# Weighted sum of gathered rows: the weights go into diagonal stationary tiles instead of into the rows

## What was changed

ScalarE no longer touches the fetched rows. For every row it writes a 128x128 tile, the identity times the token's weight, into a new tile `diag` with room for 4 parts, and waits only for the weights and for TensorE to be done with the part that used the room before. TensorE waits itself for the gathers to land and multiplies the diagonal tile with the unscaled row. To make room in SBUF, the scratch for the descriptors of GpSimd's DMAs goes from its default of 16384 bytes of each partition to 8192.

```diff
+    DIAGS = 4
...
+        diag = sb("diag", [P, DIAGS, KP, P])
...
                 for n in range(CH * PARTS):      # ScalarE
                     (t, h), part = chunk(b, n // PARTS), n % PARTS
                     act.wait_ge(S["f_weights"], b * 2 + (t + 1))
-                    act.wait_ge(arrived[n % RING], near_until(b, n))
-                    for k in range(near_rows(b, n)):
+                    value = b * (PARTS * CH) + (n + 1 - DIAGS)
+                    if not (isinstance(value, int) and value <= 0):
+                        act.wait_ge(S["part_added"], value)
+                    for k in range(KP):
                         s = h * K + part * KP + k
-                        last = act.activation(ring[:, n % RING, k, :], ring[:, n % RING, k, :], ACT.Copy,
+                        last = act.activation(diag[:, n % DIAGS, k, :], ident[:, :], ACT.Copy,
                                               scale=wgt[p][:, t, s:s + 1])
-                    g = far_of(b, n)
-                    if g is not None:
-                        s = h * K + FAR_K
-                        for half in range(2):
-                            act.wait_ge(far_arrived[g][half], b * (16 * P // 2) + (16 * P // 2 if t else 0))
-                        last = act.activation(far[:, g, :], far[:, g, :], ACT.Copy,
-                                              scale=wgt[p][:, t, s:s + 1])
-                    last.then_inc(S["part_scaled"], 1)
+                    last.then_inc(S["diags_made"], 1)
...
-                    pe.wait_ge(S["part_scaled"], b * (PARTS * CH) + (n + 1))      # TensorE
+                    pe.wait_ge(S["diags_made"], b * (PARTS * CH) + (n + 1))
+                    pe.wait_ge(arrived[n % RING], near_until(b, n))
                     g = far_of(b, n)
+                    if g is not None:
+                        side = FAR[g][0]
+                        for half in range(2):
+                            pe.wait_ge(far_arrived[g][half], b * (16 * P // 2) + (16 * P // 2 if side else 0))
                     for k in range(KP):
                         row = ring[:, n % RING, k, :] if k < near_rows(b, n) else far[:, g, :]
-                        last = mm(bank[j % 2][:, 0:ROW], ident[:, :], row,
+                        last = mm(bank[j % 2][:, 0:ROW], diag[:, n % DIAGS, k, :], row,
                                   n % PARTS == 0 and k == 0, n % PARTS == PARTS - 1 and k == KP - 1)
                     last.then_inc(S["part_added"], 1)
...
-    nc = bacc.Bacc("TRN2", target_bir_lowering=False, num_devices=1)
+    nc = bacc.Bacc("TRN2", target_bir_lowering=False, num_devices=1, dynamic_dma_scratch_size=8192)
```

More of the change, by code:

```diff
@@ L274, in build_program @@
             f_sim_ps=4, f_sim=4, f_fs=2, f_exp=2, f_weights=2, x1_kept=1, far_ready=2, far_out=32, far_in=32,
-            idx_ready=CH, part_scaled=PARTS * CH, part_added=PARTS * CH, chunk_saved=CH,
+            idx_ready=CH, diags_made=PARTS * CH, part_added=PARTS * CH, chunk_saved=CH,
             c_qT_ps=4, c_qT=4, c_kT_ps=4, c_kT=4, c_sim_ps=4, c_sm=4, c_exp=4, c_prob=4,
```

## The program it belongs to

```python
    kv_scores, indices = _pk(x, Wq_pk, pk_keys)            # (b, n, 8, 16) both
    offsets = jnp.arange(HEADS, dtype=indices.dtype) * NUM_KV
    ind = indices + offsets[None, None, :, None]
    k = jnp.einsum('bnhk,bnhkd->bnhd', kv_scores, keys_table[ind])
    v = jnp.einsum('bnhk,bnhkd->bnhd', kv_scores, values_table[ind])
```

## Baseline

| | |
|---|---|
| measured time, median of 3 | 10366.99 us (10365.56 to 10370.32) |
| the profiled execution | 10379.78 us, span 10378.0 us |
| GpSimd busy | 7671.3 us (74%) |
| TensorE matmul busy, weight load busy | 7415.7 us (71%), 6006.9 us (58%) |
| VectorE busy | 5945.7 us (57%) |
| ScalarE busy | 4452.6 us (43%) |
| mean busy share of the DMA engines | 0.4 in nearly every fortieth of the span, about 110 GB/s |

### Its profile

How to read it: one execution, slowest core, us unless ns; L and a number is a source line. 1 busy time by engine, 2 the same in 40 slices (tenths; PEclk the granted TensorE clock), 3 DMA queues, 4 the chain that set the end, 5 groups by cost and what they waited for, 6 DMA issues and landing times.

```text
span 10378.0 us, 168450 instructions
## 1 busy us (share of the span) xinstructions
PE 7415.7 (71%) x35104; PEld 6006.9 (58%) x35104; DVE 5945.7 (57%) x23656; ACT 4452.6 (43%) x11010; POOL 7671.3 (74%) x8061
## 2 busy tenths in 40 slices
PE   4577767777677777677776777776777777777776
PEld 3465556555556565565655565655666555656565
DVE  6466555565555665555665555655556655556532
ACT  3344444444444444444444444444444444444442
POOL 5777777777777777777777777777777777777772
PEclk7788888888888877887888888788878888887786
DMA  4444444444444444444444444444444444444431
GB/s 115 104 110 110 110 109 113 109 109 111 109 110 109 110 111 109 111 110 109 110 110 110 110 111 109 111 110 110 111 109 110 110 110 109 111 109 109 110 108 30
DMA packets 493988, 1119.91 MB, mean 108 GB/s; under 512 B 178374, under 2 KB 233609, under 8 KB 492778
## 3 DMA queue, kind: packets, MB, share of 16 engines
q0 software_dynamic: 385680, 1053.68, 38.5%
q1 hardware_dynamic: 107098, 53.74, 2.0%
HBM read 1102.53 MB, written 4.28 MB: 107 GB/s over the span
## 4 chain that ended last, share of the span: by engine, by line
POOL 54%; issue 19%; PE 16%; DMA 3%; DVE 3%; ACT 2%; SPq 1%; POOLq 1%; ACTq 0%; DVEq 0%
POOL ring L558 54%; PE wide L738 8%; PE bank L738 7%; DMA ring<-in_tables,idx 3%; ACT ring L586 1%; SPq L427 1%; PE wide L942 0%; POOLq L554 0%; SPq L424 0%; POOLq L555 0%; DVE sim L1216 0%; DVE fidx L1218 0%; PE wide L867 0%; ACT qT L577 0%; DVE sim L1213 0%
## 5 line engine op out<-in xcount | busy, mean ns | idle before, releaser
L558 POOL DMA_INDIRECT ring<-in_tables,idx x8035 | 7665.3, 954 | 2514.5 <-issue 2441.7
L738 PE MATMUL bank<-ring,ident 128*128 128x256 f32 x16070 | 4384.6, 431 | 1118.2 <-ACT ring L586 1078.2
L586 ACT ACTIVATE ring<-ring,wgt 128x256 f32<-128x256 f32 x8035 | 3399.9, 496 | 4038.2 <-DMA ring<-in_tables,idx 3973.2
L738 PEld LDWEIGHTS bank<-ring,ident 128*128 128x128 f32 x16070 | 3400.6, 217 | 1942.2 <-ACT ring L586 1293.0
L1103 DVE COPY kv<-bank 128x256 f32<-128x256 f32 x512 | 213.8, 422 | 1015.0 <-PE bank L738 1007.0
L577 ACT ACTIVATE att<-wide 128x512 f32<-128x512 f32 (+2 forms) x384 | 232.7, 606 | 971.7 <-PE wide L738 533.7
L1257 DVE TENSOR_TENSOR att<-wide,causal 128x384 f32<-128x384 f32 x256 | 130.9, 553 | 722.4 <-PE wide L738 718.7
L867 PE MATMUL wide<-ident,att 128*128 128x128 f32 x768 | 146.8, 343 | 534.7 <-DVE att L1274 534.1
L738 PE MATMUL wide<-att,in_s 128*128 128x64 f32 (+1 forms) x2560 | 506.0, 401 | 22.1 <-ACT qT L577 22.1
L738 PEld LDWEIGHTS wide<-att,in_s 128*128 128x128 f32 (+1 forms) x2560 | 496.3, 311 | 38.7 <-ACT qT L577 32.6
L1216 DVE TENSOR_TENSOR sim<-sim,bank 128x800 f32<-128x800 f32 x512 | 505.3, 987 | 17.7
(11 more groups left out here) (250 smaller groups left out, 9586.1 us busy)
## 6 DMA issues: line engine op xcount, KB each, us to landing
far<-in_tables SPq DMA_DIRECT2D x20096, 1.0 KB
ring<-in_tables,idx POOLq DMA_INDIRECT x8035
adja<-in_adj SPq DMA_DIRECT2D x32, 256.0 KB
adjc<-in_adj SPq DMA_DIRECT2D x32, 256.0 KB
xa<-in_x SPq DMA_DIRECT2D x32, 128.0 KB
out_x<-res SPq DMA_DIRECT2D x32, 128.0 KB
in_s<-in_inT SPq DMA_DIRECT2D x1, 2336.0 KB
fcd_s<-in_fcdT SPq DMA_DIRECT2D x1, 1024.0 KB
```

The costliest lines, as they stand in the source:

```text
L558: pool.indirect_dma_start(out=ring[:, n % RING, k, :], out_offset=None, in_=tables, in_offset=bass.IndirectOffsetOnAxis(ap=idx[p][:, t, s: ...
L586: last = act.activation(ring[:, n % RING, k, :], ring[:, n % RING, k, :], ACT.Copy, scale=wgt[p][:, t, s:s + 1])
L738: return pe.matmul(out_, lhsT, rhs, start=start, stop=stop)
```

## Expected

The prediction took GpSimd's stream of 8035 gathers to bound the kernel. From 10367 us it took off 5 us in the stream and 4 us in the tail, giving about 10358 us, between 10336 and 10374 us.

## Timing with the edit

New time over old: 0.9978, so close to no change.

The changed kernel takes 10341.8 us (median of 12 runs, 10335.8 to 10348.1) where the kernel before takes 10366.3 us (12 runs, 10360.5 to 10371.6): ratio 0.9978, 95% interval 0.9971 to 0.9985. It is 24.4 us faster, 0.24%.

What follows compares the result with a forecast made beforehand.

Steps and rivals of the forecast that it cites:

- GpSimd's stream of gathers bounds the kernel: Whole kernel: 8035 gathers, one every 1.26 us, set the time, between a head of 56 us and a tail of 191 us.
- Most listed waits of GpSimd for TensorE cost nothing: Gather stream: of 69.5 us in 171 waits, about 51 us is ordinary 0.30 us gap and no loss; 18 us remain.
- What comes back in the stream from such waits: Gather stream: 0 to 12 us of GpSimd's waiting for TensorE comes back, entered in the sum as 5 us.
- The first filling of the ring: Start of the gather stream: 8 us of GpSimd's real waiting, tied to the first weights, hardly moves.
- The tail: After the last gather starts: the last parts lose one or two rounds of scaling, 2 to 6 us, entered as 4.
- The number, size and pace of the gathers stay: Gather stream: the change leaves gathers as they are, 8035 at 0.954 us each plus some 0.30 us of issue gap.
- The danger in the smaller scratch: GpSimd waits for freed descriptors; 0.01 us more per gather gives about 10440 us; held unlikely, slower by over 0.2% 0.10.
- The reason given, three or four gathers under way: Why the slower case was held unlikely: gathers land within a few microseconds, three or four under way at a time.
- The other danger: ScalarE, at most four parts ahead of TensorE, delays front and back turns; same 10440 us case, slower by over 0.2% 0.10.

## Afterwards

### Why the prediction was right, and where it was off

The forecast was 9 us less (10358 us, with 0.68 for a change within 0.2% and 0.22 for a larger gain); the kernel became 24.4 us faster, 0.24%, so the less likely of the two came true. Direction and range held, and so did most of the reasoning; the size of the gain did not. The main cause of the gain is that ScalarE no longer waits for fetched rows: it had stood at one late row in batch 1 and so held up the gathers for 9.5 us, and in the tail it stood between the last rows and their addition.

- **GpSimd's stream of gathers bounds the kernel: right.** The 8035 gathers, one every 1.26 us, fill all but a head and a tail, after the change 58 and 185 us. ScalarE's busy time fell by 908 us (4452.6 to 3544.5) and the kernel gained 24.4.
- **Most listed waits of GpSimd for TensorE cost nothing: right.** They rose from 69.5 us in 171 waits to 93.2 us in 281, and the kernel got faster. Without the gaps above 0.4 us they come to 0.30 us each in both kernels, which is the ordinary gap between two gathers.
- **What comes back in the stream from such waits was put at about 5 us, out of 0 to 12: mis-sized, and the largest part of the outcome.** Before the change GpSimd stood still for real twice. The first filling of the ring was judged rightly (8.49 to 7.90 us). The other was one gap of 9.50 us in batch 1, and it went away whole. ScalarE had stood 22.04 us at a row that plain DMAs of SyncE bring, with landed rows and softmax work behind it, and TensorE, which waited for both, could not free slots. The prediction had these 10 us left over (18 us of real waiting less 8 for the first filling) and counted half of them. With only those five rows a batch handled the new way, and all else as before but a descriptor scratch of 12288 bytes, the gap was gone and the kernel 9.9 us faster than before on the same chip (ratio 0.9990, 0.9981 to 1.0000). With VectorE's short additions kept from running back to back as well it was 19.2 us faster (0.9972 to 0.9991), of which the spacing by itself had brought 7.3 us on another chip. With the whole change but ScalarE again waiting for rows before it writes their tiles, the gap was back at 10.46 us and the time at 10371.9 us, beside 10365.3 us of before. So about 10 of the 24.4 us are this one wait.
- **The tail, put at 4 us: somewhat under.** It went from 190.8 to 184.9 us, and from 189.5 to 185.0 in the pair with spaced additions: 4.5 to 5.9 us. In other kernels in which ScalarE still waited for rows it was 187.9 to 191.1 us, so some 3 us of its length move without this cause.
- **"The number, size and pace of the gathers stay": the step that failed.** Number and size did. Their own time fell by 20.5 us between the two profiled executions. Gathers are stretched from 0.95 to as much as 1.8 us when a run of VectorE's short additions catches them; the prediction took the mean of 0.954 us as a price of the instruction, though the same trace has a median of 946 ns and a longest of 1814. With a wait between those additions no gather in 64 such runs took 1.2 us or more, against 38 before. How much of the 24.4 us this is, medians tell better than one trace: the change is worth 24.4 us with the additions as they are and 19.4 us with them spaced, so about 5 us, with an uncertainty nearly as large (1 to 9 us by resampling the measured times). The remaining 4 us or so are spread over the other gathers, the head and the first filling.
- **The danger in the smaller scratch: rightly held small.** By itself it gave 10367.5 us against 10365.3, ratio 1.0001 (0.9991 to 1.0011). The reason given, three or four gathers under way, was a little high: in the trace of before half the groups of four had landed 2.8 us after the last of them started, at one start each 1.25 us. The other danger, ScalarE held up by being at most four parts ahead, did not show in the time: it did wait 1547.6 us for TensorE, off the path.

Shown, then: ScalarE's no longer waiting for rows is necessary for the whole gain (without it 10371.9 us); some 15 us of it are the stall in batch 1 and the tail. How long a gather is held goes by when it starts within a run of 18 additions: all of those held to 1.2 us or more had started 0.67 to 1.29 us after the run's first addition, in the kernel before, the changed one and three others alike. Open is whether the change has fewer such meetings for a reason or by luck: where ScalarE waits for the ring's rows, single executions had 27 to 46 of 64 runs with one, and the changed kernel 26.

The Trainium skill bears on the stretching ("SBUF — State Buffer", section "Who interferes with whom"): a VectorE instruction with two inputs in SBUF contends with a GpSimd instruction that reads SBUF, and the second to issue blocks. The trace of before agrees as to which operations stretch: of the 61 gathers that overlapped a product of two SBUF inputs (the one that writes the lower half of `Mp`), 60 took 0.96 us or more; of the 356 beside which VectorE ran only a comparison and a product with one input in PSUM each, 1 did. It differs on how long: the page has the ports held for one instruction, and here a gather stood through additions of 0.13 us each until 0.25 us after the last.

### What to carry to other kernels

When one engine's stream sets the time, subtract the ordinary issue gap from its listed waits and look up every gap that is left, one by one: here a single 9.5 us gap was worth more than 900 us of ScalarE's work. An engine that prepares data in place after landing makes every late transfer a block on all its other duties; preparing the other operand ahead of the data takes that away. Compare a duration's mean with its median before taking it as fixed, since the difference can be time that other engines cause and a schedule can move: of the 8 ns here, on 8035 gathers, spacing VectorE's additions took away 3 (7665.3 to 7638.2 us).

### What the runs showed of the hardware

- An indirect gather of 128 rows of 1 KB takes GpSimd 0.946 us and an issue gap of 0.30 us, and up to 1.8 us when a run of VectorE additions with both inputs in SBUF holds it. In the kernel before, 2 of the 2722 gathers beside which VectorE did nothing took 0.96 us or more. A wait of VectorE for its own previous addition, between each two, lets the gather through (8 additions then took 1.88 us instead of 0.99).
- Half the descriptor scratch (8192 for 16384 bytes of each partition) changed nothing with up to 32 gathers allowed in flight: ratio 1.0001.
- The kernel before took 10365.3 us on one chip and 10389.7 us on another. The two kernels traced on the second have a median gather of 949 ns instead of 946, and one start each 1.254 us instead of 1.251. 8035 x 3 ns are 24 us, as much as the difference; the kernel before was not traced there. Comparisons between chips need the kernel before beside them.
